# Attention projections in a four-layer transformer kernel: layer norm folded into centred query weights, first keys prepared early, a reordered chain between layers 2 and 3, and more unused matmuls

## The diff under test

- Layer 0: 24 more unused matmuls at the projections.
- The queries of layers 1 to 3: x is transposed as it is, the column means of the query weights are taken off the weights beforehand (in layer 1 the head means too), and the row scale `rstd` is applied after the projection: in layer 1 together with the bias, in layers 2 and 3 within the rotation. The centring of x and that of layer 1's queries go away. The preparation of the weights stands in layer 0's last unused-matmul place, in layer 0's experts and in layer 1's attention.
- Keys: layer 1's are centred, squared and summed during layer 0's experts; layer 2's first keys and values are projected early in layer 1's experts and rotated there on GpSimd, and the context is reloaded in layer 1's attention block.
- The chain between layers 2 and 3: the int8 product of tile 0 comes one place earlier, the keys and values of layer 3's second tile move into this chain, and its queries come one step earlier.
- At the heads of the attention blocks some unused matmuls are dropped.

```diff
+    def pool_rstd(self, pool, n, s_read, n_read):
+        wait(pool, self.s_st, n * 3 + 3)
+        wait(pool, s_read, n_read)
+        self.c.nc.gpsimd.tensor_tensor(self.rstd[:], self.ve[:], self.c.neg_half[:, 0:1], ALU.pow).then_inc(self.s_rs, 1)
...
+        def pe_F(pe, n, between=0):
...
                                         start=m == 0, stop=m == 2)
             last.then_inc(s_qk[1], 1)
+            c.pe_keep_clock(psY[:], between)
             wait(pe, s_qn[0], n)
...
@@ -705,9 +741,9 @@
                 pe.wait_ge(c.s_identity, 16)
                 for b in range(B):
                     pe_A(pe, b)
-                c.pe_keep_clock(psY[:], 4)
-                pe_F(pe, 0)
-                c.pe_keep_clock(psY[:], 2)
+                c.pe_keep_clock(psY[:], 10)
+                pe_F(pe, 0, 10)
+                c.pe_keep_clock(psY[:], 10)
                 pe_F(pe, 1)
                 pe_FT(pe, 0)
...
+                pe.wait_ge(c.s_late, c.n_late)
+                pe.wait_ge(s_pT, N)
+                pe.wait_ge(s_nothing, 5)
+                bank = psP[:].rearrange("p h n -> p (h n)")
+                for k in range(KC):
+                    last = nc.tensor.matmul(bank[:, 0:DM], c.mean_rows[:], c.w["L1q"][:, k, :], start=k == 0, stop=k == KC - 1)
+                last.then_inc(s_means, 1)
+                c.pe_keep_clock(psS[:].rearrange("p h n -> p (h n)"), 6)
                 pe_Y(pe, N - 1)
...
+            def times(to, a, table):
+                if by is None:
+                    return v.tensor_tensor(to, a, table, ALU.mult)
+                return v.scalar_tensor_tensor(to, a, by, table, ALU.mult, ALU.mult)
+            link(dve, times(f(t1[:]), f(src), bc(c.cos2[:, b, :], 1, 32)))
             for i in range(2):
-                last = v.tensor_tensor(f(t2[:])[:, :, i:8:2], f(src)[:, :, 1 - i:8:2], bc(c.sin2[:, b, i:8:2], 1, 32), ALU.mult)
+                last = times(f(t2[:])[:, :, i:8:2], f(src)[:, :, 1 - i:8:2], bc(c.sin2[:, b, i:8:2], 1, 32))
             last.then_inc(s_left, 1)
             dve.wait_ge(s_left, j + 1)
             wait(dve, s_read, j - 1)
...
+        def dve_scale(dve, j):
+            wait(dve, s_q, j + 1)
+            wait(dve, scale[j].s_rs, 1)
+            nc.vector.scalar_tensor_tensor(qr[j][:], qbank(j), scale[j].rstd[:], w["L1q"][:, KC, :], ALU.mult,
+                                           ALU.add).then_inc(s_qc, 1)
...
+        def key_norm(eng, ops, j):
+            eng.wait_ge(s_krstd, 2)
+            ops.tensor_tensor(h3(kn[j][:]), h3(kr[j][:]), bc(k16[:, 1, j, :], 2, HD), ALU.mult).then_inc(s_kn[j], 1)
+            eng.wait_ge(s_kn[j], 1)
+            ops.tensor_tensor(h3(kr[j][:]), h3(kn[j][:]), bc(w["L1nw"][:, 1, :], 1, NH), ALU.mult).then_inc(s_kn[j], 1)
+            eng.wait_ge(s_kn[j], 2)
+            ops.tensor_tensor(h3(kr[j][:]), h3(kr[j][:]), bc(w["L1nb"][:, 1, :], 1, NH), ALU.add).then_inc(s_kn[j], 1)
...
+        def pe_means(pe):
+            bank = psE[:, 0:HG, :].rearrange("p h n -> p (h n)")
+            for i, m in enumerate(("L2", "L3")):
+                for k in range(KC):
+                    last = nc.tensor.matmul(bank[:, i * DM:(i + 1) * DM], c.mean_rows[:], w[m + "q"][:, k, :],
+                                            start=k == 0, stop=k == KC - 1)
+                last.then_inc(s_means, 1)
...
+        def pool_rows(pool):
+            pool.wait_ge(s_meansc, 1)
+            for i, m in enumerate(("L2", "L3")):
+                nc.gpsimd.tensor_tensor(w[m + "q"][:], w[m + "q"][:], bc(c.w_means[:, 1 + i, :], 1, KC), ALU.subtract).then_inc(s_rows, 1)
...
+        def pe_A(pe, j):
...
+                wait(pe, s_vc, 1)
                 wait(pe, s_8, j - 1)
             for k in range(KC):
-                last = nc.tensor.transpose(qbank(j)[:, k * P:(k + 1) * P], ln[b].xn[:, k * P:(k + 1) * P], c.ident[:])
+                last = nc.tensor.transpose(abank(j)[:, k * P:(k + 1) * P], c.x[:, b, k * P:(k + 1) * P], c.ident[:])
...
                 pe.wait_ge(c.s_late, c.n_late)
-                c.pe_keep_clock(nowhere, 7)
                 if not L1:
                     pe_TK(pe, 0)
                 for j in range(B):
                     pe_A(pe, j)
-                c.pe_keep_clock(nowhere, 2)
                 for j in range(B):
                     pe_Q(pe, j)
                 if L1:
                     pe_TK(pe, 0)
-                    c.pe_keep_clock(nowhere, 10)
+                    pe_means(pe)
                     pe_TK(pe, 1)
-                    c.pe_keep_clock(nowhere, 10)
+                c.pe_keep_clock(nowhere if not L1 else psE[:, HG:, :].rearrange("p h n -> p (h n)"), 4)
                 pe_TQ(pe, 0)
-                c.pe_keep_clock(nowhere, 2 if L1 else 4)
+                if not L1:
+                    c.pe_keep_clock(nowhere, 4)
                 pe_scores(pe, ms=0)
                 if L1:
                     pe_TQ(pe, 1)
...
                         pe_turn_back(pe, m - 1 if L1 else m)
+                    if not L1 and m == 7:
+                        pe_8a(pe, 0)
                     if not L1 and m == 9:
...
-                        if m == 8:
-                            pe_K(pe, 3)
-                        if m == 9:
-                            pe_8b(pe, 1)
+                            pe_8b(pe, 0)
                         if m == 10:
                             pe_A(pe, 3)
+                            pe_Q(pe, 3)
                     if ahead(m + 1):
                         pe_TM(pe, m + 1)
...
-                            pe_8b(pe, 0)
+                            pe_K(pe, 3)
                             pe_turn_back(pe, 8)
+                            pe_V(pe, 3)
+                            c.pe_keep_clock(psS[:, 0:HG, :].rearrange("p h n -> p (h n)"), 6)
+                            pe_A(pe, 2)
                             pe_TO(pe, 1)
-                            pe_A(pe, 2)
                             pe_Q(pe, 2)
                             pe_Y(pe, 1)
                             c.pe_keep_clock(psS[:, 0:HG, :].rearrange("p h n -> p (h n)"), 4)
                             pe_TQ(pe, 2)
+                            pe_TK(pe, 3)
                             pe_scores(pe, ms=8)
                             pe_TM(pe, 8)
-                        if m == 8:
-                            pe_V(pe, 3)
                         if m == 9:
-                            pe_TK(pe, 3)
-                        if m == 10:
...
                 v = nc.vector
-                for j in range(B):
-                    dve_stats(dve, j)
                 dve.wait_ge(c.s_late, c.n_late)
+                dve_stats(dve, 0)
                 if L1:
                     v.memset(eps[:], 1e-6).then_inc(s_eps, 1)
-                    dve_centre(dve, True)
+                    dve_stats(dve, 1)
+                    key_norm(dve, v, 0)
+                    dve_scale(dve, 0)
+                    dve_KL(dve, 0)
+                    dve_scale(dve, 1)
                     for j in range(B):
-                        dve_apply(dve, j)
-                    dve_variance(dve, True)
-                    dve_norm(dve, True)
-                    dve_centre(dve, False)
+                        dve_variance(dve, j)
+                    dve_norm(dve, 0)
+                    dve_KL(dve, 1)
+                else:
                     dve_KL(dve, 0)
-                    dve_KL(dve, 1)
-                    dve_variance(dve, False)
-                    dve_norm(dve, False)
-                else:
-                    dve_K(dve, 0)
-                    for j in range(B):
-                        dve_apply(dve, j)
-                    dve_KL(dve, 0)
+                    dve_stats(dve, 1)
                     dve_Q(dve, 0)
                 dve_QL(dve, 0)
+                if L1:
+                    dve_norm(dve, 1)
                 dve_M(dve, 0)
...
-                            dve_R(dve, 1)
-                            dve_apply(dve, 2)
                             dve_Q(dve, 2)
                             dve_Y(dve, 1)
                             dve_QL(dve, 2)
+                            dve_KL(dve, 3)
                             dve_8a(dve, 1)
                             dve_M(dve, 8)
                             dve_8b_apply(dve, 1)
                             dve_MB(dve, 8)
                         if m == 9:
+                            dve_8c(dve, 1)
                             dve_stats(dve, 3)
+                        if m == 10:
+                            dve_Q(dve, 3)
                         if m == 11:
-                            dve_Q(dve, 3)
                             dve_QL(dve, 3)
...
                 if L1:
                     nc.gpsimd.tensor_tensor(sel[:], bc(c.seg_rows[:], 1, HG), bc(shift[:], 2, P), ALU.mult).then_inc(s_sel, 1)
+                    for j in range(B):
+                        pool_ln(pool, j)
+                    key_norm(pool, nc.gpsimd, 1)
                     for k in range(KC):
```

(131 more changed lines are left out.)

268 lines of the change are left out of this document (139 added, 129 removed).

## What the kernel has to compute

```python
x = x + L0_xattn(_layernorm(x), ctx, ...)          # 16 heads of 128
x = x + L0_ffn(_layernorm(x), ...)                 # 8 experts, top 2
x = x + L1_xattn(_layernorm(x), ctx, ...)          # 16 heads of 16
x = x + L1_ffn(_layernorm(x), ...)                 # 16 experts, top 6
x = x + L2_xattn(_layernorm(x), ctx, pos, pos, ...)  # 32 heads of 8, rotated
x = x + L2_ffn(_layernorm(x), ...)                 # int8 product
x = x + L3_xattn(_layernorm(x), ctx, pos, pos, ...)
x = x + L3_ffn(_layernorm(x), ...)                 # 16 experts and a shared one

def _layernorm(x, eps=1e-05):
    m, v = jnp.mean(x, -1, keepdims=True), jnp.var(x, -1, keepdims=True)
    return (x - m) / jnp.sqrt(v + eps)

# L1_xattn: a second norm, over the 16 elements of each head
q = _ln((x @ Wq + bq).reshape(b, s1, H, HD), qn_w, qn_b)
k = _ln(kv[..., :HD], kn_w, kn_b)
# L2_xattn and L3_xattn
q = apply_axial_rope((x @ Wq).reshape(b, n, N_HEADS, HEAD_DIM), pos_map)
k = apply_axial_rope(k.reshape(b, ctx_n, N_HEADS, HEAD_DIM), ctx_pos_map)
```

## The kernel as it stood

| | |
|---|---|
| median of 3 runs | 402.21 us (400.18 to 405.32) |
| profiled execution | 404.5 us |
| its span, slowest core | 402.7 us (cores: 387.8 to 402.7) |
| PE, DVE, ACT, POOL busy | 84%, 66%, 42%, 39% |
| granted TensorE clock, mean of the slowest core | 0.911 of full speed |
| granted clock in 10 to 20, 20 to 30, 30 to 40 us | 0.83, 0.83, 0.89 |
| granted clock in 130 to 140, 250 to 260, 300 to 310 us | 0.84, 0.66, 0.66 |

### Its profile

How to read it: one execution, slowest core, us unless ns; L and a number is a source line. 1 busy time by engine, 2 the same in 40 slices (tenths; PEclk the granted TensorE clock), 3 DMA queues, 4 the chain that set the end, 5 groups by cost and what they waited for, 6 DMA issues and landing times. The chain is left out here.

```text
span 402.7 us, 7009 instructions; the slowest of 8 cores (387.8 to 402.7 us)
## 1 busy us (share of the span) xinstructions
PE 338.3 (84%) x2476; PEld 262.2 (65%) x2476; DVE 266.7 (66%) x577; ACT 170.6 (42%) x365; POOL 157.9 (39%) x170
## 2 busy tenths in 40 slices
PE   7586999878997678787998998789958898889895
PEld 3265888865786335454998987446634465468895
DVE  4546789854368754874479984655674676547985
ACT  2455665621462323721766523224430345333641
POOL 0465163630002229701323333857243463014762
PEclk9888999989599898988999999677996789999999
DMA  7869605210000800004514000800000000070000
GB/s 182 296 123 196 222 18 201 69 43 2 1 2 0 315 40 0 1 2 143 223 54 185 1 2 0 341 13 2 2 2 2 0 2 2 2 312 2 0 2 26
DMA packets 12416, 30.50 MB, mean 76 GB/s; under 512 B 4567, under 2 KB 8285, under 8 KB 10462
## 3 DMA queue, kind: packets, MB, share of 16 engines
q1 hardware_dynamic: 12382, 30.06, 22.4%
HBM read 29.79 MB, written 0.26 MB: 75 GB/s over the span
## 5 line engine op out<-in xcount | busy, mean ns | idle before, releaser
L129 DVE TENSOR_TENSOR moe_wl<-moe_raw,moe_wh 128x768 fp32r<-128x768 f32 x39 | 43.0, 1122 | 0.7 <-ACT moe_wh L121 0.7
L121 ACT CAST moe_wh<-moe_raw 128x768 fp32r<-128x768 f32 x47 | 38.5, 836 | 7.6 <-PE L1moe_psY L2030 7.6
L1278 ACT ACTIVATE L_pT<-L_psE 128x1024 f32<-128x1024 f32 x20 | 20.5, 1024 | 38.7 <-PE L_psE L1242 38.6
L1257 DVE TENSOR_REDUCE L_mxp<-L_psS 128x8 f32<-128x1024 f32 (+2 forms) x24 | 24.7, 1043 | 14.2 <-PE L_psS L1233 14.2
L1959 POOL TENSOR_TENSOR L1moe_hl<-L1moe_hf,L1moe_hh 128x256 fp32r<-128x256 f32 (+1 forms) x24 | 18.9, 787 | 38.0 <-ACT L1moe_hh L2271 37.8
L430 POOL TENSOR_TENSOR moe_wl<-moe_raw,moe_wh 128x1024 fp32r<-128x1024 f32 x9 | 21.7, 2406 | 7.9 <-ACT moe_wh L420 7.2
L420 POOL CAST moe_wh<-moe_raw 128x1024 fp32r<-128x1024 f32 x8 | 10.1, 1262 | 30.9 <-DMA moe_raw<-in_L_attn 14.5
L2017 PE MATMUL L1moe_psGU<-L1moe_xh,moe_wh 128*128 128x256 f32 (+1 forms) x96 | 19.8, 287 | 2.6 <-ACT moe_wh L121 1.3
L76 PE MATMUL L_psE<-nothing 128*128 128x512 bf16 x62 | 18.2, 426 | 3.9 <-PEq L1962 3.9
L129 POOL TENSOR_TENSOR moe_wl<-moe_raw,moe_wh 128x768 fp32r<-128x768 f32 x10 | 18.4, 1844 | 5.2 <-DVE L3moe_hl L1959 5.0
L1121 POOL TENSOR_TENSOR L_qbh<-L_qh,mask 128x512 fp32r<-128x512 f32 x12 | 12.5, 1040 | 17.8 <-DVE L_ql L1198 17.8
(11 more groups left out here) (393 smaller groups left out, 1065.2 us busy)
## 6 DMA issues: line engine op xcount, KB each, us to landing
moe_raw<-in_L_pack SPq DMA_DIRECT2D x15, 1152.0 KB, 7.5
moe_raw<-in_L_attn SPq DMA_DIRECT2D x12, 512.0 KB, 8.6
moe_raw<-in_L_pack SPq DMA_DIRECT2D x2, 768.0 KB, 6.7
x<-in_x SPq DMA_DIRECT2D x1, 256.0 KB, 3.6
w_L1q<-in_L_xattn_Wq SPq DMA_DIRECT2D x1, 256.0 KB
w_L1d<-in_L_xattn_Wkv_dca SPq DMA_DIRECT2D x1, 256.0 KB
w_L1o<-in_L_xattn_Wo SPq DMA_DIRECT2D x1, 256.0 KB
w_L2q<-in_L_xattn_Wq SPq DMA_DIRECT2D x1, 256.0 KB
```

The lines of the kernel that those rows point to most:

```text
L121: copy(self.c.wh[:, s], self.c.raw[:, s]).then_inc(self.s_hi, 1)
L129: ops.tensor_tensor(self.c.wl[:, s], self.c.raw[:, s], self.c.wh[:, s].bitcast(F32), ALU.subtract).then_inc(self.s_lo, 1)
L1257: v.tensor_reduce(dst[:, :, :, i], src[:, :, :, a:z], AX.X, ALU.max, negate=True).then_inc(s_mx, 1)
L1278: nc.scalar.activation(pT[m % 2][:], psE[:], ACT.Exp, scale=SCALE).then_inc(s_ex, 1)
```

## A guess before measuring

Three serial chains at the heads of attention blocks, no engine's throughput, bound the kernel. Sum: 7.5 + 4.5 + 1.5 + 3.0 + 0.5 - 1.5 - 1.0 = 14.5 us less, so 387.7, predicted as 388 us, 380 to 395 in 8 of 10 cases.

## Measured

The kernel now needs 3.2% less time.

The changed kernel took 396.86 us in the median of 20 executions (387.07 to 405.99), the kernel before 402.66 us (399.14 to 409.21). The compared executions give a ratio of 0.968 [0.962, 0.973]: 3.2% faster, about 13 us. The profiled execution took 389.29 us with a span of 387.5 us on its slowest core (380.2 to 387.5 over the eight).

What follows compares the result with a forecast made beforehand.

Steps and rivals of the forecast that it cites:

- score matmuls at half clock: Behind the attention heads: fewer unused matmuls there may leave score matmuls at half clock, a loss of 1 us.
- Late projections leave layer 1's experts: End of layer 1's experts: late key and value projections, which hold up the last down products, leave; 1.5 us less.
- The rival: Clock falls after the heads, loaded GpSimd and VectorE delay weight splitting in expert stages; all given back, 406 us.
- Layer 1's head: First statistics to first query diagonal, 18.9 us before: expected about 11 to 12 us, 7.5 us less.
- Layer 2's head: Chain of 11.4 us: key rotation, statistics and centring leave its front, transposes start it; 4.5 us less.
- Between layers 2 and 3: Statistics to transpose leaves the path, 2.1 us; earlier int8 product and second-tile queries 1.5; together 3.5, less 0.5 for key work.
- Key work in the chain: Between layers 2 and 3: the key work put in costs about 0.5 us.
- Layer 0's experts: VectorE, nearly full at their end, takes on sums, variances and weight means: 1.5 us more.
- Layer 0's unused matmuls: Extra matmuls fill real waits, where the clock was at 0.83; loads pace that stretch, so only 0.5 us less.

## Review

### Why the prediction was right about the total and wrong in several terms

The prediction had 388 us (380 to 395) from a sum of -14.5 us. The kernel came out about 13 us shorter by the ratio 0.968 [0.962, 0.973], at 387 to 390 us in the compared executions. What bounds the kernel was read rightly: serial chains at the heads of the attention blocks, not an engine's throughput.

**The main cause of the gain is that the three heads became shorter by 15.3 us together**: 18.8 to 13.2 us in layer 1, 11.4 to 6.6 in layer 2, 14.6 to 9.7 between layers 2 and 3 (medians of eight cores; between layers 2 and 3 counted from layer 2's last exponential, elsewhere from the first statistics, to the first query diagonal). In the heads the largest part is the fold: x is transposed at once and the scale is applied behind the projection. With the fold alone undone the ratio came back to 0.990 [0.984, 0.996], the median core rose from 383.1 to 391.4 us, and the heads grew by 2.6, 3.2 and 3.3 us. About 3 us more, behind the heads, were that experiment's own, as its order was made for the fold, so 8 us is an upper bound. With the early keys alone undone the heads grew by 4.6 us and the median core by 5.4, with the old order between layers 2 and 3 by 4.0 and 5.5. These prices overlap and don't add up.

**6.2 us were given back in the profiled execution, most of it by the clock.** It costs 2.6 us in layer 1's experts, about 1.2 of 1.9 us in layer 2's exponentials (25.2 in the median, 24.0 on cores at full speed), and some 0.6 of 1.7 us in layer 0's experts. The prediction gave 1.0 us for score matmuls at half clock behind the heads. In layer 2 that is where it fell: four of eight cores took 26.3 to 26.5 us for the first to eighth exponential at a clock of 0.84 to 0.85, the others 24.0 to 24.1. In most cores of the later runs this loss is absent, so the 1.2 us are this execution's and no fixed price. In layer 1 the stretch from the first query diagonal to the first exponential was at half clock before the change already (0.50, 7.8 us) and stayed so (0.51 to 0.57, 7.9 us).

- *Late projections leave layer 1's experts: -1.5 us.* Measured +2.6 us (66.4 to 69.1). This is the step with the wrong sign. Before the change the projections did stand ahead of the last down products (246.08 us). But the same change, by `if early_kv ... else`, puts the early key projections where nine unused matmuls stood at the start of the stage, and the prediction didn't count those. With 20 matmuls in the first 7.2 us in place of 42 the granted clock there was 0.66 in place of 1.00. With the nine back and nothing else touched the stage took 66.5 us at a clock of 1.00, and the median core was 3.2 us shorter (two executions). Cores that kept full speed without the nine took 66.1 us. So even without the loss of clock, taking the late projections away gives at most 0.3 us and not 1.5. The rival, that GpSimd's additional 9 us of key and weight work delays the splitting of weights, is ruled out for this stage by the run with the nine back: that work was still there.
- *Layer 1's head: -7.5 us.* Measured -5.6. The mechanism held, the size of the steps that stay didn't. The prediction took VectorE's steps at their old lengths of about 0.4 us, counted it a gain that GpSimd shares the keys' norm, and another that GpSimd has tile 0's key diagonals behind it by then. The engines collide: beside GpSimd two steps of the keys' norm took 0.73 and 0.83 us, and the three of the queries' norm 1.00, 1.15 and 1.15. With GpSimd made to wait for the queries' norm, these three took 0.43, 0.42 and 0.42, the first query transpose moved from 11.5 to 9.8 us behind the head's start, and the first exponential from 21.1 to 20.5. The first query diagonal, the end of this term, came later (14.2 in place of 13.2), as the key diagonals then stood ahead of it. So the contention costs 1.7 us on the way to the transposes, about what is missing. Whether some order has both gains wasn't tried.
- *Layer 2's head: -4.5 us.* Measured -4.8. Putting the key rotation back cost 3.3 us here, undoing the fold 3.2. The two overlap, as both must be gone before x's transposes start the head.
- *Between layers 2 and 3: -3.0 us, key work included, with 2.1 by the fold.* Measured -4.9. The sum was too low and its split was wrong. The prediction read 2.1 us from x's statistics to its transposes as time that the norm takes off the path. With the fold but the old order x's last addition to its transposes took 3.35 us, 3.15 before the change and 2.4 after it. TensorE stood waiting 3.77 us for layer 2's output, which its order had ahead of x's transposes. Undoing the order alone made the chain 4.0 us longer (9.7 to 13.7), undoing the fold alone 3.3. Together that is more than the 4.9 us gained, so prices by part don't add. Part of it goes with the clock: 0.77 before in this stretch (core 2), 0.75 with the old order, 1.00 after; four query matmuls took 2.07 us with the old order and 1.13 after. The new order brought six unused matmuls with it, and what they do for the clock wasn't tried apart.
- *Key work in the chain: +0.5 us.* Up to 0.3 us of it shows: the last step of the queries' rotation takes 0.73 us beside GpSimd's rotation of the keys and 0.42 with the old order, where GpSimd is idle then. The earlier int8 product costs 0.7 us among the exponentials ahead of the chain (24.0 us in place of 23.4 on cores at full speed, 23.5 with the old order), which the prediction had at nothing.
- *Layer 0's experts: +1.5 us.* Measured +1.7, of which +1.1 at full speed (30.9 to 31.9 or 32.0). Of the causes given, sums and variances of keys don't show: with that work taken out again one core at full speed still took 32.2 us. What is left of the change there is the centring of the query weights. Whether it costs the 1.1 us wasn't tried alone.
- *Layer 0's unused matmuls: -0.5 us.* Worth nothing. With the old numbers the time at the lower clock in the first 40 us was 11.2 us in place of 4.7, and layer 0's experts started at 92.9 us either way. That loads pace this stretch, as the prediction said, fits; the DMA engines were 90% busy in 10 to 20 us.

Early keys give 1.3 us in layer 1's head and 3.3 in layer 2's. In layer 1, 3 to 4 were expected when they were undone. Of that head's 5.6 us, the fold has 2.6; the other 1.7 us weren't tried apart (the queries' centring that is gone, the keys' norm shared with GpSimd).

That the total came out near the forecast is partly luck. The three heads were forecast at 15.0 us and gave 15.3, because layer 1's head missed by 1.9 us to one side and the chain between the layers by as much to the other. Layer 1's experts missed by 4.1 us. And the sum of the stages stands for a median core, which became 11.6 us shorter (394.7 to 383.1), while the metric is the slowest core, which became about 13 us shorter. The measured time lay about 7 us above the median core before and 5 after. Why wasn't looked into.

### What to carry to other kernels

When a change replaces unused matmuls by real work at another moment, count what TensorE does in the first microseconds of the stage behind it. Nine matmuls decided on 2.6 us of a stage of 66. Before a step is taken off a chain, read what the engine that comes next has ahead in its own order: between the layers the fold brought x's transposes no sooner until they stood before the wait for the output. An early start of GpSimd isn't free if VectorE works at the same moment on the chain with both inputs in SBUF: three such steps took 3.3 us in place of 1.3.

### What the runs showed of the hardware

VectorE's elementwise steps with two inputs from SBUF, 128x256 in f32, take 0.42 us alone and 1.00 to 1.15 us beside GpSimd's 128x512 diagonals, which themselves take 1.04 to 1.22 us in place of 1.04. A step with one of its inputs in PSUM (L1075) took 0.47 us beside GpSimd's work and without it. The Trainium skill, page "SBUF — State Buffer", section "Who interferes with whom", says: "A DVE instruction with two SBUF inputs contends with a GpSimd instruction that reads SBUF". The traces agree, by 0.42 us alone against 1.15 us beside the diagonals.

A short stretch with few matmuls at the start of a stage had a price further on: with 20 matmuls in the first 7.2 us the clock was 0.66 there and still 0.77 in the next 4.0 us, in which TensorE was busy throughout, and a stage with 503 matmuls became 2.5 us longer.
